# A decoder layer's feed-forward tail: tiles interleaved on VectorE, the last six scaled on ScalarE

## The chip, the core and the metric

The kernel runs on one core of a Trainium2 chip. The metric is the time of one execution in device microseconds; lower is better. All data are float32.

## What is computed

One decoder layer with three parts, each followed by a residual and a normalisation over the 128 features. The input is 32 sequences of 64 tokens of 128 features (`B, S, D = 32, 64, 128`). The first part is self-attention with 16 heads of 64 and a relative position bias, the second a windowed cross-attention with 16 heads of 8, the third a feed-forward in which the last token of each sequence chooses one of 8 experts (256 hidden features each) for the whole sequence. The change lies in the third part and its normalisation:

```python
def _L0_ffn_ref(hidden_states, Wp1, bp1, Wp2, bp2, W1, b1, W2, b2, Wo, bo):
    last = hidden_states[:, -1, :]
    logits = jax.nn.gelu(last @ Wp1 + bp1, approximate=False) @ Wp2 + bp2
    action_probs = jax.nn.softmax(logits, axis=-1)
    sel = jnp.argmax(action_probs, axis=-1)
    w1 = W1[sel]
    w2 = W2[sel]
    h = jax.nn.gelu(jnp.einsum('bsh,bhf->bsf', hidden_states, w1) + b1[sel][:, None, :], approximate=False)
    reasoned = jnp.einsum('bsf,bfh->bsh', h, w2) + b2[sel][:, None, :]
    out = reasoned @ Wo + bo
    return hidden_states + 0.3 * out
x = _layernorm(x + _L0_attn_ref(x, ...), axis=-1)
x = _layernorm(x + _L0_xattn_ref(x, ctx_1024, ctx_1024, mask_BxS2_bf1, ...), axis=-1)
x = _layernorm(x + _L0_ffn_ref(x, ...), axis=-1)
return x
```

with `_layernorm(x) = (x - mean) / sqrt(var + 1e-5)` and no learned scale.

## The kernel before, in words

The 2048 tokens are 16 tiles (`NT`) of 128 tokens, two sequences each. The first two parts run as a software pipeline over tiles (the functions `step`), and the feed-forward begins inside and behind the last step. The sequences are routed in three groups, `GROUPS = ((0, B - 6), (B - 6, 2), (B - 4, 4))`: the first 26 sequences (tiles 0 to 12), then 2 (tile 13), then 4 (tiles 14 and 15). For a group, TensorE computes the logits, VectorE adds the bias and takes the maximum (`route_logits`), ScalarE takes the exponential, for the last group GpSimd does with a power of e (`pexp`, L618), and VectorE takes sum, reciprocal, probabilities and index and writes the chosen experts to `sel` (`route_probs`, `route_index`).

For each tile of the feed-forward:

- Each sequence's expert weights (one block of 514 columns, both matrices and a bias) are copied to the ring `wsel` of `WS = 8` slots: the first sequence's by ScalarE (`choose`, L388), the second's by a DMA on SyncE's queue (`choose1`, L291), which for tiles 14 and 15 is a copy on VectorE (`copy1`, L924).
- TensorE makes the hidden features (`up`, L1110), ScalarE the four GELUs (`gelus`, L378, a ring of `HB = 4`), TensorE the output (`down`, L1335 and L1340).
- VectorE adds 0.3 of it to the residual (`tile_add`, L934, semaphore `y3_ok`), takes statistics (L942), their aggregate (L947) and the variance plus epsilon (L949, `ve3_ok`). GpSimd raises that to the power -0.5 (`ln3`, L596, `rs3_ok`). VectorE then scales the tile (`scale`, L918, `out_ok`), one tile later, between the statistics and the aggregate of the next.
- SyncE stores the tile (`store`, L295) when `out_ok` counts it. Its queue holds, in this order, `store(0)`, the weight transfer for tile 10, `store(1)`, the one for 11, `store(2)`, the one for 12, `store(3)`, the one for 13, and then the other stores.

TensorE works `up` four tiles ahead of `down`. `down(t)` needs the bank that the residual of tile t-4 has read, and `gelus(t)` the ring slot that `down(t-4)` has read. ScalarE's end of the program is `choose(14)`, `gelus(12)`, `choose(15)` and the last GELUs; `choose(14)` and VectorE's `copy1` of tiles 14 and 15 wait for the last group's `sel`. `apart` is a semaphore increment put between a wait and an instruction.

Of the kernel before, what the change touches and what calls it, by code (L numbers as in the profile page):

```python
# [24 lines left out]
ALU = mybir.AluOpType  # L25
ACT = mybir.ActivationFunctionType
AX = mybir.AxisListType.X

B, S, D = 32, 64, 128
TOK = B * S  # L30
P = 128
NT = TOK // P
# [10 lines left out]
EPS = 1e-5  # L43
# [6 lines left out]
LEAD = 3  # L50

GROUPS = ((0, B - 6), (B - 6, 2), (B - 4, 4))

# [13 lines left out]
def build(nc, din, out_dram):  # L69
    with ExitStack() as ctx:  # L70
        def sb(name, shape, dt=F32):
            return ctx.enter_context(nc.sbuf_tensor(name, shape, dt))
# [32 lines left out]
        def v_bank(u):  # L105
# [12 lines left out]
        bias = sb("bias", [P, J, S])  # L118
# [51 lines left out]
        on = sb("on", [P, H, XD])  # L170
        ot = sb("ot", [P, P])
        z2, x2s = sb("z2", [P, D]), sb("x2s", [P, D])
        st1, st2, st3 = (sb(n, [P, 6]) for n in ("st1", "st2", "st3"))
        mv1, mv2 = (sb(n, [P, 2]) for n in ("mv1", "mv2"))
        ve1, ve2, rs1, rs2 = (sb(n, [P, 1]) for n in ("ve1", "ve2", "rs1", "rs2"))
        mv3, ve3, rs3 = sb("mv3", [P, 2, 2]), sb("ve3", [P, 2]), sb("rs3", [P, 2])
        half = sb("half", [P, 1])
        warm = sb("warm", [P, P])
        x2 = sb("x2", [P, TOK])
# [25 lines left out]
            z1_ok st1_ok mv1_ok ve1_ok rs1_ok x1_ok x1b_ok x1t_ps x1t_sb q_ps q_ok  # L205
            s2_ps s2_in s2_mx s2_sub s2_exp pt2_ps pt2_sb pv2_ps corr_ok den_ok rc2_ok on_ok ot_ps ot_sb wox_ps
            z2_ok st2_ok mv2_ok ve2_ok rs2_ok x2_ok x2_keep x2t_ps x2t_sb
            w2_ps w2_sb b2_ps b2_sb ohw_ok oh_ok route_set lg_sub hid_ps hid_sb lg_ps lg_sb lm_ok pexp_ok ls_ok lr_ok prob_ok pm_ok ix_ok ixw0_ok ixw_ok ixr_ok sel_ok
            wsel0_ok wsel1_ok h_ps h_sb f_ps y3_ok st3_ok mv3_ok ve3_ok rs3_ok out_ok out_st""".split()
        s = {n: sem(n) for n in names}  # L210
        wsel1_ld = [sem("wsel1_ld%d" % i) for i in range(WS)]
# [4 lines left out]
        def _(sp):  # L216
# [74 lines left out]
                sp.dma_start(wsel[:, t % WS, 1, :], w12[:, bass.ds(e, WEXP)]).then_inc(wsel1_ld[t % WS], 16)  # L291

            def store(t):
                sp.wait_ge(s["out_ok"], t + 1)
                sp.dma_start(out_dram[t * P:(t + 1) * P, :], x2[:, t * D:(t + 1) * D]).then_inc(s["out_st"], 16)  # L295

            sp.wait_ge(s["sel_ok"], 1)
# [11 lines left out]
        def _(act):  # L309
            A = nc.scalar.activation  # L310
# [57 lines left out]
            def route_exp(g):  # L368
                n = GROUPS[g][1]
                act.wait_ge(s["lm_ok"], g + 1)  # L370
                A(pe_[0:n, :], lg[0:n, :], ACT.Exp, bias=lm[0:n, 0:1]).then_inc(s["pexp_ok"], 1)

            def gelus(t):
                need(act, s["f_ps"], t - HB + 1)
                act.wait_ge(s["h_ps"], t + 1)
                for f in range(FC):
                    for b in range(2):
                        A(ht[:, t % HB, b, f, :], up_bank(t)[:, (b * FC + f) * P + b * S:(b * FC + f) * P + b * S + S],  # L378
                          ACT.Gelu, bias=wsel[:, t % WS, b, O_B1 + f:O_B1 + f + 1]).then_inc(s["h_sb"], 1)
# [143 lines left out]
            choose(14)  # L523
            gelus(12)
            choose(15)
            for t in range(13, NT):
                gelus(t)

        @block.gpsimd  # L530
        def _(pool):
            pl = nc.gpsimd
# [58 lines left out]
                    scale2(t - 1)  # L591
                    keep2(t - 1)

            def ln3(t, c):
                pool.wait_ge(s["ve3_ok"], t + 1)
                pl.tensor_tensor(rs3[:, c:c + 1], ve3[:, c:c + 1], half[:, :], ALU.pow).then_inc(s["rs3_ok"], 1)  # L596

            normalise1(0, 0)
            normalise1(0, 1)
# [5 lines left out]
            step(NT - 2, 0, NP - 1, fill=False)  # L605
            step(NT - 1, 1, NP - 1, nxt=False)

            ln3(0, 0)
            ln3(1, 1)
            ln3(2, 0)  # L610
            scale2(NT - 1)
            ln3(3, 1)
            keep2(NT - 1)
            ln3(4, 0)
            ln3(5, 1)
            pool.wait_ge(s["route_set"], 3)
            pool.wait_ge(s["lg_sub"], 1)
            pl.tensor_tensor(pe_[:, :], ebase[:, :], lg[:, :], ALU.pow).then_inc(s["pexp_ok"], 1)  # L618
            for t in range(6, NT):
                ln3(t, t % 2)  # L620

        @block.vector
        def _(dve):
            v = nc.vector
# [286 lines left out]

            def scale(t):
                c = t % 2
                dve.wait_ge(s["rs3_ok"], t + 1)
                cols = slice(t * D, (t + 1) * D)
                v.tensor_scalar(x2[:, cols], x2[:, cols], mv3[:, c, 0:1], rs3[:, c:c + 1], ALU.subtract, ALU.mult  # L918
                                ).then_inc(s["out_ok"], 1)

            def copy1(t):
# [1 line left out]
                e = dve.value_load(sel[0:1, 2 * t + 1:2 * t + 2], min_val=0, max_val=(E - 1) * WEXP)  # L923
                v.tensor_copy(wsel[:, t % WS, 1, :], w12[:, bass.ds(e, WEXP)]).then_inc(s["wsel1_ok"], 1)  # L924

            def tile(t):
                tile_add(t)
                tile_norm(t)

            def tile_add(t):  # L930
                dve.wait_ge(s["f_ps"], t + 1)
                dve.wait_ge(s["x2_keep"], t + 1)
                cols = slice(t * D, (t + 1) * D)
                v.scalar_tensor_tensor(out=x2[:, cols], in0=down_bank(t), scalar=0.3, in1=x2[:, cols],  # L934
                                       op0=ALU.mult, op1=ALU.add).then_inc(s["y3_ok"], 1)

            def tile_norm(t):
                c = t % 2
                cols = slice(t * D, (t + 1) * D)
                dve.wait_ge(s["y3_ok"], t + 1)  # L940
                apart(dve, s["wait_apart"])
                v.bn_stats(st3[:, :], x2[:, cols]).then_inc(s["st3_ok"], 1)  # L942
                if t:
                    scale(t - 1)
                dve.wait_ge(s["st3_ok"], t + 1)
                apart(dve, s["wait_apart"])
                v.bn_aggr(mv3[:, c, :], st3[:, :]).then_inc(s["mv3_ok"], 1)  # L947
                dve.wait_ge(s["mv3_ok"], t + 1)
                v.tensor_scalar(ve3[:, c:c + 1], mv3[:, c, 1:2], EPS, None, ALU.add).then_inc(s["ve3_ok"], 1)  # L949

            for hh in range(2):
                max2(NT - 1, hh)
# [17 lines left out]
            dve.wait_ge(s["lm_ok"], 3)  # L971
            n = GROUPS[2][1]
            v.tensor_scalar(lg[0:n, :], lg[0:n, :], lm[0:n, 0:1], None, ALU.add).then_inc(s["lg_sub"], 1)
            tile_add(6)
            route_probs(2)
            route_index(2)
            dve.wait_ge(s["sel_ok"], 3)
            copy1(NT - 2)
            copy1(NT - 1)
            route_onehot(2)  # L980
            tile_norm(6)
            for t in range(7, NT):
                tile(t)
            scale(NT - 1)

        @block.tensor
        def _(pe):
# [111 lines left out]
            def up(t):  # L1100
                need(pe, s["h_sb"], 2 * FC * (up_before(t) + 1))
                for f in range(FC):
                    for b in range(2):
                        if f == 0 and b == 0:
                            pe.wait_ge(s["wsel0_ok"], t + 1)
                        elif f == 0 and t < NT - 2:
                            pe.wait_ge(wsel1_ld[t % WS], 16 * (t // WS + 1))
                        elif f == 0:
                            pe.wait_ge(s["wsel1_ok"], t - NT + 3)
                        last = mm(up_bank(t)[:, (b * FC + f) * P:(b * FC + f + 1) * P],  # L1110
                                  wsel[:, t % WS, b, f * P:(f + 1) * P], x2t[:, t * P:(t + 1) * P],
                                  start=True, stop=True)
                last.then_inc(s["h_ps"], 1)
# [261 lines left out]
            route_logits(2, G[:, 0, :])  # L1375
            down(7)
            up(11)
            for t in range(8, NT):
                if t + 4 < NT:
                    if t == 8:  # L1380
                        pe.wait_ge(s["lg_sb"], 3)
                    up(t + 4)
                down(t)

# [52 lines left out]
```

## Time and profile before

| what | value |
| --- | --- |
| time, median of 3 runs | 322.47 us (322.45 to 322.47) |
| the profiled execution | 320.99 us |
| its span, first to last instruction | 319.2 us |
| TensorE matmul busy | 286.9 us, 90% |
| TensorE weight loads busy | 229.5 us, 72% |
| VectorE busy | 242.6 us, 76% |
| ScalarE busy | 193.1 us, 60% |
| GpSimd busy | 103.5 us, 32% |
| mean granted TensorE clock | 0.987 of full |

The profile is one execution, 1.8 us longer than its span. PE is TensorE, PEld its weight loads, DVE VectorE, ACT ScalarE, POOL GpSimd, SP SyncE; a q behind a name is that engine's sequencer or queue. A busy TensorE is not one at its peak, as matmuls overlap. The feed-forward's tail, in which all of the change lies, is the stretch from 283 us on.

### The profile page before, as it was taken

How to read it: one execution, taken by the hardware profiler on the slowest of the kernel's cores; microseconds unless marked ns; L12 is line 12 of the kernel's file. 1: busy time of each engine (PE TensorE's matmuls, PEld its weight loads, DVE VectorE, ACT ScalarE, POOL GpSimd, SP SyncE). 2: the span in 40 equal slices, each digit the busy share in tenths (PEclk: the TensorE clock that was granted, in tenths of full speed). 3: DMA queues.
4: the chain of work that ended last, by engine and by line, in shares of the span. 5: the costliest groups of instructions: out<-in, count | busy, mean ns of one | idle time of the engine just before them, and what ended most of it. 6: DMA issues, size and time to landing. Idle time of an engine off the chain costs nothing.

```text
span 319.2 us, 10448 instructions
## 1 busy us (share of the span) xinstructions
PE 286.9 (90%) x3968; PEld 229.5 (72%) x3968; DVE 242.6 (76%) x669; ACT 193.1 (60%) x417; POOL 103.5 (32%) x164
## 2 busy tenths in 40 slices
PE   6699799999999999999999999999999797999890
PEld 5666677787777777777777777777777576877660
DVE  1477387969796979697969796979697987477585
ACT  3366566666666666666566555665565847698540
POOL 4004223323343334333432343243324132122333
PEclk9799999999999999999999999999999999999997
DMA  7450047000100010001000100010000001522211
GB/s 203 121 137 17 2 138 199 18 2 18 36 17 0 16 33 16 0 16 33 16 0 16 33 16 0 16 33 16 0 16 16 2 0 68 202 77 97 70 45 49
DMA packets 20135, 14.50 MB, mean 45 GB/s; under 512 B 4808, under 2 KB 18128, under 8 KB 20112
## 3 DMA queue, kind: packets, MB, share of 16 engines
q1 hardware_dynamic: 19568, 13.71, 14.2%
q10 hardware_dynamic: 416, 0.29, 0.4%
q8 instruction: 14, 0.23, 0.3%
q0 software_dynamic: 128, 0.20, 0.3%
q14 instruction: 9, 0.07, 0.1%
HBM read 9.45 MB, written 1.06 MB: 33 GB/s over the span
## 4 chain that ended last, share of the span: by engine, by line
PE 50%; DVE 22%; ACT 10%; issue 10%; POOL 3%; DMA 3%; DVEq 1%; ACTq 0%; SPq 0%; POOLq 0%
PE AV L992 8%; PE AV L993 6%; PE AV L994 6%; PE TR L1217 6%; PE SC L1035 5%; PE G L1062 4%; ACT at L414 3%; DVE mx L680 3%; ACT s L341 3%; DMA w<-in_WqT 3%; PE TR L1000 3%; PE TR L1252 2%; DVE s L637 2%; DVE s L685 2%; DVE mx L644 2%
## 5 line engine op out<-in xcount | busy, mean ns | idle before, releaser
L562 POOL TENSOR_TENSOR p<-s,rc 128x512 f32<-128x512 f32 x32 | 33.4, 1042 | 45.5 <-DVE rc L662 45.5
L324 ACT ACTIVATE Y<-AV 128x512 f32<-128x512 f32 x48 | 28.6, 597 | 24.6 <-PE AV L994 23.1
L583 POOL TENSOR_TENSOR rs<-ve,half 128x1 f32<-128x1 f32 x16 | 8.8, 550 | 106.3 <-DVE ve L824 106.3
L1217 PE MATMUL TR<-wo,at 128*64 128x128 f32 x512 | 31.5, 276 | 5.4 <-ACT at L414 5.4
L1217 PEld LDWEIGHTS TR<-wo,at 128*64 128x64 f32 x512 | 27.6, 137 | 9.1 <-ACT at L414 9.1
L1035 PE MATMUL SC<-Y,xts 128*64 128x256 f32 x256 | 31.4, 386 | 2.0 <-DVE s L673 1.3
L992 PE MATMUL AV<-xhi,mhi 128*128 128x256 f32 x96 | 30.0, 313 | 0.0
L993 PE MATMUL AV<-xlo,mhi 128*128 128x256 f32 x96 | 26.9, 280 | 0.0
L994 PE MATMUL AV<-xhi,mlo 128*128 128x256 f32 x96 | 26.8, 279 | 0.0
L328 ACT ACTIVATE V<-AV 128x512 f32<-128x512 f32 x32 | 19.1, 596 | 12.7 <-PE AV L994 12.1
L1035 PEld LDWEIGHTS SC<-Y,xts 128*64 128x64 f32 x256 | 16.8, 136 | 12.3 <-DVE s L673 2.8
L337 ACT ACTIVATE s<-s 128x512 f32<-128x512 f32 x32 | 19.8, 630 | 9.1 <-DVE s L650 9.0
L685 DVE TENSOR_TENSOR s<-s,mx 128x512 f32<-128x512 f32 x32 | 23.1, 762 | 0.0
L637 DVE TENSOR_TENSOR s<-SC,bias 128x512 f32<-128x512 f32 x32 | 20.8, 685 | 3.1 <-PE SC L1035 2.6
L656 DVE TENSOR_REDUCE sm<-s 128x8 f32<-128x512 f32 x32 | 21.6, 676 | 1.1 <-ACT s L337 1.1
L397 ACT ACTIVATE pt<-TR 128x512 f32<-128x512 f32 x32 | 17.4, 595 | 7.9 <-PE TR L1000 7.2
L992 PEld LDWEIGHTS AV<-xhi,mhi 128*128 128x128 f32 x96 | 18.1, 188 | 4.6 <-ACT Y L324 2.7
L553 POOL TENSOR_TENSOR kbd<-ktb,headmask 128x256 f32<-128x256 f32 x32 | 21.2, 684 | 0.0
L1062 PE MATMUL G<-vbd,pt 128*64 128x18 f32 x512 | 17.3, 210 | 4.3 <-ACT pt L346 4.3
L1062 PEld LDWEIGHTS G<-vbd,pt 128*64 128x64 f32 x512 | 16.7, 138 | 5.8 <-ACT pt L346 5.8
L341 ACT ACTIVATE s<-s 128x512 f32<-128x512 f32 x32 | 19.2, 626 | 2.8 <-DVE s L685 2.8
L680 DVE TENSOR_REDUCE mx<-s 128x8 f32<-128x512 f32 x32 | 20.5, 681 | 0.5
(181 smaller groups left out, 736.6 us busy)
## 6 DMA issues: line engine op xcount, KB each, us to landing
wsel<-w SPq DMA_DIRECT2D x14, 257.0 KB, 2.3
ctxt<-in_ctxT SPq DMA_DIRECT2D x8, 128.0 KB, 2.3
xk<-in_x SPq DMA_DIRECT2D x8, 128.0 KB, 2.1
w<-in_W SPq DMA_DIRECT2D x1, 1024.0 KB
wsel<-in_W2T SPq DMA_DIRECT2D x1, 1024.0 KB
out_x<-x SPq DMA_DIRECT2D x16, 64.0 KB, 1.5
xt_in<-in_xTr SPq DMA_DIRECT2D x7, 128.0 KB, 2.4
xts<-in_xT SPq DMA_DIRECT2D x7, 128.0 KB, 2.3
```

Of the source, the lines that this page charges most:

```text
L324: A(Y[:, :, u, :], y_bank(u).rearrange("p (a t) -> p a t", a=2), ACT.Copy).then_inc(s["y_sb"], 1)
L341: A(s2[:, J * hh:J * hh + J], s2[:, J * hh:J * hh + J], ACT.Exp).then_inc(s["s2_exp"], 1)
L562: pl.tensor_tensor(p1[:, js, :, :].rearrange("p j b k -> p (j b) k"), s1[:, js, :, :].rearrange("p j b k -> p (j b) k"), rc1[:, js, :].rea ...
L637: v.tensor_tensor(s1[:, js, :, :], SC[:, hh, :].rearrange("p (j b k) -> p j b k", j=4, b=2), bias[:, js, :].unsqueeze(2).broadcast_to([P, ...
L680: v.tensor_reduce(mx2[:, heads(hh)], s2[:, heads(hh), :], axis=AX, op=ALU.max).then_inc(s["s2_mx"], 1)
L685: v.tensor_tensor(s2[:, heads(hh), :], s2[:, heads(hh), :], wide2(mx2, hh), ALU.subtract).then_inc(s["s2_sub"], 1)
L992: mm(out, lhi, rhi, start=True, stop=False)
L993: mm(out, lhi, rlo, start=False, stop=False)
L994: return mm(out, llo, rhi, start=False, stop=True)
L1035: last = mm(dst[:, :, b, :], xts[:, c * P + b * S:c * P + (b + 1) * S], Y[:, par, 4 * hh:4 * hh + 4, c * P + b * S:c * P + (b + 1) * S], s ...
L1062: last = mm(G[b * S:(b + 1) * S, 0, m * 2 * VW:(m + 1) * 2 * VW], pt2[:, m, b * S:(b + 1) * S], vbd[:, c, b, m, :], start=True, stop=True)
L1217: last = mm(TR[b * S:(b + 1) * S, 0, 0:D], at[:, j, b, :], wo[:, j, :], start=(j == 0), stop=(j == J - 1))
```

## The change

On VectorE a tile's five operations are interleaved with those of its neighbours: residual of tile t, aggregate of t-1, statistics of t, variance of t-1, scaling of t-2. The statistics get two buffers, and mean, variance and factor one column for each tile. The scaling of tiles 10 to 15 (`TA = 10`) moves to ScalarE, as scale and bias of one activation; for it GpSimd computes the bias `nb3`, minus mean times factor, behind each of the last six powers. The scaling of tile 10 stands between the GELUs of tiles 14 and 15. Tiles 6 and 7 stand whole ahead of the last group's probabilities, where only the residual of tile 6 stood. TensorE's `down(8)` to `down(10)` and `up(13)` to `up(15)` change places so that `up(14)` comes behind `down(10)`. GpSimd's powers stand one tile later around the second normalisation's, and that of tile 5 now stands behind `pexp`.

```diff
@@ -50,6 +50,7 @@
 LEAD = 3
 
 
+TA = 10
 GROUPS = ((0, B - 6), (B - 6, 2), (B - 4, 4))
 
 
@@ -170,10 +171,12 @@
         on = sb("on", [P, H, XD])
         ot = sb("ot", [P, P])
         z2, x2s = sb("z2", [P, D]), sb("x2s", [P, D])
-        st1, st2, st3 = (sb(n, [P, 6]) for n in ("st1", "st2", "st3"))
+        st1, st2 = (sb(n, [P, 6]) for n in ("st1", "st2"))
+        st3 = sb("st3", [P, 2, 6])
         mv1, mv2 = (sb(n, [P, 2]) for n in ("mv1", "mv2"))
         ve1, ve2, rs1, rs2 = (sb(n, [P, 1]) for n in ("ve1", "ve2", "rs1", "rs2"))
-        mv3, ve3, rs3 = sb("mv3", [P, 2, 2]), sb("ve3", [P, 2]), sb("rs3", [P, 2])
+        mv3 = sb("mv3", [P, NT, 2])
+        ve3, rs3, nb3 = (sb(n, [P, NT]) for n in ("ve3", "rs3", "nb3"))
         half = sb("half", [P, 1])
         warm = sb("warm", [P, P])
         x2 = sb("x2", [P, TOK])
...
@@ -291,7 +294,10 @@
                 sp.dma_start(wsel[:, t % WS, 1, :], w12[:, bass.ds(e, WEXP)]).then_inc(wsel1_ld[t % WS], 16)
 
             def store(t):
-                sp.wait_ge(s["out_ok"], t + 1)
+                if t < TA:
+                    sp.wait_ge(s["out_ok"], t + 1)
+                else:
+                    sp.wait_ge(s["out2_ok"], t - TA + 1)
                 sp.dma_start(out_dram[t * P:(t + 1) * P, :], x2[:, t * D:(t + 1) * D]).then_inc(s["out_st"], 16)
 
             sp.wait_ge(s["sel_ok"], 1)
@@ -369,6 +375,12 @@
                 n = GROUPS[g][1]
                 act.wait_ge(s["lm_ok"], g + 1)
                 A(pe_[0:n, :], lg[0:n, :], ACT.Exp, bias=lm[0:n, 0:1]).then_inc(s["pexp_ok"], 1)
+
+            def scale(t):
+                act.wait_ge(s["nb3_ok"], t - TA + 1)
+                cols = slice(t * D, (t + 1) * D)
+                A(x2[:, cols], x2[:, cols], ACT.Identity, bias=nb3[:, t:t + 1], scale=rs3[:, t:t + 1]
+                  ).then_inc(s["out2_ok"], 1)
 
             def gelus(t):
                 need(act, s["f_ps"], t - HB + 1)
@@ -523,8 +535,12 @@
             choose(14)
             gelus(12)
             choose(15)
-            for t in range(13, NT):
-                gelus(t)
+            gelus(13)
+            gelus(14)
+            scale(10)
+            gelus(15)
+            for t in range(11, NT):
+                scale(t)
 
 
         @block.gpsimd
@@ -591,9 +607,13 @@
                     scale2(t - 1)
                     keep2(t - 1)
 
-            def ln3(t, c):
+            def ln3(t):
                 pool.wait_ge(s["ve3_ok"], t + 1)
-                pl.tensor_tensor(rs3[:, c:c + 1], ve3[:, c:c + 1], half[:, :], ALU.pow).then_inc(s["rs3_ok"], 1)
+                pl.tensor_tensor(rs3[:, t:t + 1], ve3[:, t:t + 1], half[:, :], ALU.pow).then_inc(s["rs3_ok"], 1)
+                if t >= TA:
+                    pool.wait_ge(s["rs3_ok"], t + 1)
+                    pl.tensor_scalar(nb3[:, t:t + 1], mv3[:, t, 0:1], rs3[:, t:t + 1], -1.0, ALU.mult, ALU.mult
+                                     ).then_inc(s["nb3_ok"], 1)
 
             normalise1(0, 0)
             normalise1(0, 1)
@@ -605,19 +625,18 @@
             step(NT - 2, 0, NP - 1, fill=False)
             step(NT - 1, 1, NP - 1, nxt=False)
 
-            ln3(0, 0)
-            ln3(1, 1)
-            ln3(2, 0)
+            ln3(0)
+            ln3(1)
             scale2(NT - 1)
-            ln3(3, 1)
+            ln3(2)
             keep2(NT - 1)
-            ln3(4, 0)
-            ln3(5, 1)
+            ln3(3)
+            ln3(4)
             pool.wait_ge(s["route_set"], 3)
             pool.wait_ge(s["lg_sub"], 1)
             pl.tensor_tensor(pe_[:, :], ebase[:, :], lg[:, :], ALU.pow).then_inc(s["pexp_ok"], 1)
-            for t in range(6, NT):
-                ln3(t, t % 2)
+            for t in range(5, NT):
+                ln3(t)
 
 
         @block.vector
@@ -912,10 +931,9 @@
 
 
             def scale(t):
-                c = t % 2
                 dve.wait_ge(s["rs3_ok"], t + 1)
                 cols = slice(t * D, (t + 1) * D)
-                v.tensor_scalar(x2[:, cols], x2[:, cols], mv3[:, c, 0:1], rs3[:, c:c + 1], ALU.subtract, ALU.mult
+                v.tensor_scalar(x2[:, cols], x2[:, cols], mv3[:, t, 0:1], rs3[:, t:t + 1], ALU.subtract, ALU.mult
                                 ).then_inc(s["out_ok"], 1)
 
             def copy1(t):
@@ -923,31 +941,36 @@
                 e = dve.value_load(sel[0:1, 2 * t + 1:2 * t + 2], min_val=0, max_val=(E - 1) * WEXP)
                 v.tensor_copy(wsel[:, t % WS, 1, :], w12[:, bass.ds(e, WEXP)]).then_inc(s["wsel1_ok"], 1)
 
-            def tile(t):
-                tile_add(t)
-                tile_norm(t)
-
-            def tile_add(t):
+            def residual3(t):
                 dve.wait_ge(s["f_ps"], t + 1)
                 dve.wait_ge(s["x2_keep"], t + 1)
                 cols = slice(t * D, (t + 1) * D)
                 v.scalar_tensor_tensor(out=x2[:, cols], in0=down_bank(t), scalar=0.3, in1=x2[:, cols],
                                        op0=ALU.mult, op1=ALU.add).then_inc(s["y3_ok"], 1)
 
-            def tile_norm(t):
-                c = t % 2
-                cols = slice(t * D, (t + 1) * D)
+            def statistics3(t):
                 dve.wait_ge(s["y3_ok"], t + 1)
                 apart(dve, s["wait_apart"])
-                v.bn_stats(st3[:, :], x2[:, cols]).then_inc(s["st3_ok"], 1)
-                if t:
-                    scale(t - 1)
+                v.bn_stats(st3[:, t % 2, :], x2[:, t * D:(t + 1) * D]).then_inc(s["st3_ok"], 1)
+
+            def aggregate3(t):
                 dve.wait_ge(s["st3_ok"], t + 1)
                 apart(dve, s["wait_apart"])
-                v.bn_aggr(mv3[:, c, :], st3[:, :]).then_inc(s["mv3_ok"], 1)
+                v.bn_aggr(mv3[:, t, :], st3[:, t % 2, :]).then_inc(s["mv3_ok"], 1)
+
+            def variance3(t):
                 dve.wait_ge(s["mv3_ok"], t + 1)
-                v.tensor_scalar(ve3[:, c:c + 1], mv3[:, c, 1:2], EPS, None, ALU.add).then_inc(s["ve3_ok"], 1)
-
+                v.tensor_scalar(ve3[:, t:t + 1], mv3[:, t, 1:2], EPS, None, ALU.add).then_inc(s["ve3_ok"], 1)
+
+            def tile(t):
+                residual3(t)
+                if t:
+                    aggregate3(t - 1)
+                statistics3(t)
+                if t:
+                    variance3(t - 1)
+                if 2 <= t < TA + 2:
+                    scale(t - 2)
 
             for hh in range(2):
                 max2(NT - 1, hh)
@@ -971,17 +994,18 @@
             dve.wait_ge(s["lm_ok"], 3)
             n = GROUPS[2][1]
             v.tensor_scalar(lg[0:n, :], lg[0:n, :], lm[0:n, 0:1], None, ALU.add).then_inc(s["lg_sub"], 1)
-            tile_add(6)
+            tile(6)
+            tile(7)
             route_probs(2)
             route_index(2)
             dve.wait_ge(s["sel_ok"], 3)
             copy1(NT - 2)
             copy1(NT - 1)
             route_onehot(2)
-            tile_norm(6)
-            for t in range(7, NT):
+            for t in range(8, NT):
                 tile(t)
-            scale(NT - 1)
+            aggregate3(NT - 1)
+            variance3(NT - 1)
 
 
         @block.tensor
@@ -1375,11 +1399,16 @@
             route_logits(2, G[:, 0, :])
             down(7)
             up(11)
-            for t in range(8, NT):
-                if t + 4 < NT:
-                    if t == 8:
-                        pe.wait_ge(s["lg_sb"], 3)
-                    up(t + 4)
+            pe.wait_ge(s["lg_sb"], 3)
+            up(12)
+            down(8)
+            up(13)
+            down(9)
+            down(10)
+            up(14)
+            down(11)
+            up(15)
+            for t in range(12, NT):
                 down(t)
```

The places at which rows move most. VectorE around the last group's probabilities (`ls<-pexp` is their first operation, `lg<-lg,lm` the subtraction that `pexp` waits for; `x<-SC,x` a residual, `x<-x,mv,rs` a scaling), before:

```order
L741 TENSOR_TENSOR lg<-G,bp 4x8
L743 TENSOR_REDUCE lm<-lg 4x1
L973 TENSOR_SCALAR lg<-lg,lm 4x8
L934 SCALAR_TENSOR_TENSOR x<-SC,x 128x128
L748 TENSOR_REDUCE ls<-pexp 4x1
L750 RECIPROCAL lr<-ls 4x1
```

and with the change:

```order
L996 TENSOR_SCALAR lg<-lg,lm 4x8
L948 SCALAR_TENSOR_TENSOR x<-SC,x 128x128
L959 BN_AGGR mv<-st 128x2
L954 BN_STATS st<-x 128x6
L963 TENSOR_SCALAR ve<-mv 128x1
L936 TENSOR_SCALAR x<-x,mv,rs 128x128
L948 SCALAR_TENSOR_TENSOR x<-SC,x 128x128
L959 BN_AGGR mv<-st 128x2
L954 BN_STATS st<-x 128x6
L963 TENSOR_SCALAR ve<-mv 128x1
L936 TENSOR_SCALAR x<-x,mv,rs 128x128
L767 TENSOR_REDUCE ls<-pexp 4x1
```

Between the subtraction and the probabilities there was one operation, now there are ten; the second scaling is that of tile 5.

GpSimd from the last group's power to its end, before (`rs<-ve,half` is `ln3`), ahead of it the start of its program, where the row ISA of L562 stands alone:

```order
L538 MEMSET half 128x1
L539 MEMSET vbd 128x576
L542 MEMSET vbd 64x32 x2
L562 ISA
L562 TENSOR_TENSOR p<-s,rc 128x512 x2
```

```order
L574 TENSOR_TENSOR x<-x2s 128x128
L596 TENSOR_TENSOR rs<-ve,half 128x1 x2
L618 TENSOR_TENSOR pexp<-ebase,lg 128x8
L596 TENSOR_TENSOR rs<-ve,half 128x1 x10
L70 UNCONDITIONAL_BRANCH
```

and the end with the change (`nb<-mv,rs` is the new bias):

```order
L637 TENSOR_TENSOR pexp<-ebase,lg 128x8
L612 TENSOR_TENSOR rs<-ve,half 128x1 x6
L615 ISA
L615 TENSOR_SCALAR nb<-mv,rs 128x1
L612 TENSOR_TENSOR rs<-ve,half 128x1
```

The last two rows then stand in turn to the end, six `nb` in all. The six powers behind `pexp` are those of tiles 5 to 10. A row ISA stands ahead of the first `nb` and ahead of no later one; GpSimd has no TENSOR_SCALAR anywhere else.

## Rows read from the trace of the kernel before

**Rows 1.** The waits from 297 us on: in total, times, longest.

```profile
POOL rs L596 <- DVE ve L949: 12.2, 11, 4.8
```

**Rows 2.** TensorE: tile 12's first product, the last ones of tiles 13 to 15.

```profile
297.95 1.06 PE L1110 MATMUL G<-x2t,wsel 128*128 128x128 f32 x8
308.45 0.66 PE L1340 MATMUL AV<-wsel,ht 128*64 128x128 f32 x8
309.40 0.66 PE L1340 MATMUL SC<-wsel,ht 128*64 128x128 f32 x8
310.40 0.66 PE L1340 MATMUL SC<-wsel,ht 128*64 128x128 f32 x8
```

**Rows 3.** VectorE in order of time, from one residual to the next: start, length.

```profile
312.27 0.29 DVE L934 SCALAR_TENSOR_TENSOR x<-AV,x 128x128 f32<-128x128 f32 x1
312.70 0.29 DVE L942 BATCH_NORM_STATS2 st<-x 128x6 f32<-128x128 f32 x1
313.00 0.35 DVE L918 TENSOR_SCALAR x<-x,mv,rs 128x128 f32<-128x128 f32 x1
313.26 0.17 DVE L947 BATCH_NORM_AGGREGATE mv<-st 128x2 f32<-128x6 f32 x1
313.47 0.15 DVE L949 TENSOR_SCALAR ve<-mv 128x1 f32<-128x1 f32 x1
313.56 0.29 DVE L934 SCALAR_TENSOR_TENSOR x<-SC,x 128x128 f32<-128x128 f32 x1
```

**Rows 4.** The end, in order of time: GpSimd's last power, VectorE's last two operations.

```profile
316.27 0.55 POOL L596 TENSOR_TENSOR rs<-ve,half 128x1 f32<-128x1 f32 x1 [0.74 <-DVE ve L949]
316.04 0.15 DVE L949 TENSOR_SCALAR ve<-mv 128x1 f32<-128x1 f32 x1
316.86 0.34 DVE L918 TENSOR_SCALAR x<-x,mv,rs 128x128 f32<-128x128 f32 x1 [0.67 <-POOL rs L596]
```

**Rows 5.** VectorE around the last two routes, in order of time, with GpSimd's `pexp`.

```profile
292.94 0.35 DVE L735 TENSOR_SCALAR x2s<-z,mv,rs 128x128 f32<-128x128 f32 x1
295.14 0.24 DVE L934 SCALAR_TENSOR_TENSOR x<-AV,x 128x128 f32<-128x128 f32 x1
297.54 0.14 DVE L741 TENSOR_TENSOR lg<-G,bp 4x8 f32<-4x8 f32 x1
297.90 0.22 DVE L973 TENSOR_SCALAR lg<-lg,lm 4x8 f32<-4x8 f32 x1
298.27 1.65 POOL L618 TENSOR_TENSOR pexp<-ebase,lg 128x8 f32<-128x8 f32 x1
299.95 0.15 DVE L748 TENSOR_REDUCE ls<-pexp 4x1 f32<-4x8 f32 x1 [1.63 <-POOL pexp L618]
303.81 0.28 DVE L942 BATCH_NORM_STATS2 st<-x 128x6 f32<-128x128 f32 x1
```

**Rows 6.** SyncE's queue, in order of time, and the DMAs' landing.

```profile
292.73 0.34 SPq L295 DMA_DIRECT2D out_x<-x  x1
293.76 0.50 SPq L291 DMA_DIRECT2D wsel<-w  x1
wsel<-w SPq DMA_DIRECT2D x3, 257.0 KB, 2.3
```

**Rows 7.** ScalarE: a copy of 128x128, one tile's GELUs, a table load.

```profile
276.62 0.28 ACT L351 ACTIVATE ot<-G 128x128 f32<-128x128 f32 x1 [0.68 <-PE G L1068]
280.36 0.93 ACT L378 ACTIVATE ht<-TR,wsel 128x64 f32<-128x64 f32 x4
281.49 1.28 ACT L500 ACT_TABLE_LOAD   x1
```

**Rows 8.** GpSimd: two small memsets, the second waiting for the first.

```profile
4.26 0.35 POOL L542 MEMSET vbd<- 64x32 f32 x2
```

**Rows 9.** GpSimd's line 562, and its first operation in order of time.

```profile
L562 POOLq MODIFY_POOL_CONFIG  x2: 6/6/6, 4.5 to 4.6; - x2
23.25 1.04 POOL L562 TENSOR_TENSOR p<-s,rc 128x512 f32<-128x512 f32 x1 [18.64 <-DVE rc L662]
```

More of the change, by code:

```diff
@@ L207, in build @@
             z2_ok st2_ok mv2_ok ve2_ok rs2_ok x2_ok x2_keep x2t_ps x2t_sb
-            w2_ps w2_sb b2_ps b2_sb ohw_ok oh_ok route_set lg_sub hid_ps hid_sb lg_ps lg_sb lm_ok pexp_ok ls_ok lr_ok prob_ok pm_ok ix_ok ixw0_ok ixw_ok ixr_ok sel_ok
+            w2_ps w2_sb b2_ps b2_sb ohw_ok oh_ok nb3_ok out2_ok route_set lg_sub hid_ps hid_sb lg_ps lg_sb lm_ok pexp_ok ls_ok lr_ok prob_ok pm_ok ix_ok ixw0_ok ixw_ok ixr_ok sel_ok
             wsel0_ok wsel1_ok h_ps h_sb f_ps y3_ok st3_ok mv3_ok ve3_ok rs3_ok out_ok out_st""".split()
```

## The prediction

> **What bounds the kernel now.** I read the table of waits of the tail first [rows 1]: GpSimd's `rs` waits for VectorE's `ve`, tile by tile, 12.2 us in all. The engines' orders of time come next, and TensorE's says that its last product ends at 311.06 [rows 2], long before the last tile is scaled. VectorE's and GpSimd's say how the two are tied. One tile costs VectorE 1.29 us [rows 3]: from the start of its residual (L934) 0.43 to the statistics, 0.30 to the scaling of the tile ahead, 0.26 to the aggregate, 0.21 to the variance, 0.09 to the next residual. The 0.43 and the 0.21 hold waits of VectorE for its own last result. The scaling starts 0.04 us after GpSimd's `rs` has ended, so the 0.55 us power on GpSimd lies in the loop too [rows 4]. After the last variance (316.04) come the power, the scaling, which ends at 317.20, and the last store; the span ends at 319.2 [rows 4]. What counts is when the last scaled tile exists, 317.20 now.
>
> **VectorE, interleaved.** The new order is residual t, aggregate t-1, statistics t, variance t-1, scaling t-2. The aggregate sits in the 0.43 after the residual, the variance 0.21 after the statistics (the scaling's record of 0.35 holds VectorE for 0.26 to 0.27, some 0.08 less than its length [rows 3]; so the statistics' 0.29 for 0.21 once nothing is waited for), then 0.09, then the scaling's 0.26. That is 0.99 us a tile, and 0.73 without a scaling, which is what tiles 12 to 15 have.
>
> **VectorE up to the last route.** Up to tile 3 VectorE waits for TensorE between tiles. That tile, right ahead of `x2s`, ends some 0.23 earlier by the same steps, so `x2s` and the second route's index chain start at 292.71 in place of 292.94. The chain takes 2.20 to the next residual [rows 5], so tile 4 starts at 294.91, tile 5 at 295.90, and the logits at 296.89 in place of 297.54. The subtraction comes 0.36 later, at 297.25; its result reaches GpSimd 0.31 after its start (0.22 of its own and the 0.09 that stand between a variance's end and its power), so GpSimd's `pexp` runs from 297.56 to 299.21 (now 298.27 to 299.92).
>
> **Two tiles under that wait.** VectorE now idles 1.63 us for `pexp` [rows 5]. Tiles 6 and 7 stand there in the change: residual 6 at 297.39, residual 7 at 298.38, and the scaling of tile 5 would be due at 299.11. But its `rs` is the power queued on GpSimd behind `pexp`: 299.23 to 299.78. So the scaling runs at 299.82 and the probabilities at 300.08, 0.13 later than the 299.95 of now. The route is not quicker, but two tiles are done. Tile 8 starts 0.13 after the 303.81 at which tile 6's statistics stand now, at 303.94; then tile 9 at 304.93, tile 10 at 305.92, tile 11 at 306.91. The variance of tile 10, now inside tile 11, is issued 0.64 later, at 307.55; GpSimd has it 0.23 later and ends its power at **308.33**.
>
> **SyncE's queue.** The scaling of tile t comes a tile later, and SP's stores stand between its weight transfers: store 2 is ahead of the transfer for tile 12 [rows 6]. Scaling 2 then ends at 295.97, the store goes out at 296.01 (292.73 now), the transfer some 1.06 later at 297.07, and its data are there 2.3 later, at 299.4. TensorE reaches tile 12's first product at 297.95 and waits some 1.2 us for them, with everything queued behind. The next transfer lands at 301.0, when TensorE gets there. From 301.15 on I lay out TensorE's pieces at 0.95 for a `down` (308.45 to 309.40) and 1.05 for an `up` [rows 2]: down 10 done at 304.1, up 15 at 307.15, down 15 at 310.95, against 311.06 now. The cost of that edit is nothing at the end, but VectorE's gain cannot get past 311.0.
>
> **ScalarE.** Six scalings of 128x128 at the 0.28 of its nearest row, the copy `ot` [rows 7]; the far end is a table load (1.28) ahead of them, but the program has none there. Its first one stands ahead of tile 15's GELUs, so it queues what TensorE's last product needs. That hurts only if `nb` of tile 10 is late.
>
> **GpSimd: `nb`, and what stands ahead of it.** The operation itself has no row. It lies between the 0.15 of a small memset [rows 8] and the 0.55 of the 128x1 power [rows 4]; I take 0.29, the geometric middle. A wait for its own result costs 0.06 at most (the two memsets, each of which waits for the one ahead, take 0.35 together: 0.05 between them). So a tile costs GpSimd 0.55 + 0.06 + 0.29 = 0.90 us. [...]
>
> [...]
>
> **The sum.** The first `nb` starts at 308.33 + 6.9 = 315.23. Five more tiles at 0.90 and the last `nb` of 0.29 end at 320.02. ScalarE's last scaling runs from 320.06 to 320.34. Nothing else is later: tile 15's GELUs run from about 315.9 to 316.8 (four take 0.93 [rows 7]), TensorE's last product ends near 317.2, and tile 15's variance 1.1 later at 318.3, ahead of GpSimd's turn for it at 319.1. 320.34 against 317.20 is 3.14 us more. The profiled execution took 320.99 us, its span 319.2 and 1.8 around it; the median of the runs is 322.47, 1.5 above it, and I carry the difference over: 322.47 + 3.1 = **325.6 us**, slower by 1.0%.
>
> [...]
>
> **Numbers.** Forecast, a reload of some 4 to 10 us: 0.80. Rival (a) 0.12, (b) 0.05, (c) 0.02, other 0.01; (d) is inside the cases. The range goes from a reload of 4.4 us (323.1) to one of 8.9 with `nb` at its dear end (329.2). That leaves out (a), (b) and (c), 2 in 10. A measurement of this kernel can tell 0.2%, 0.65 us, from no change. Slower by more than that: 0.81; faster by more: 0.17; within it: 0.02.
>
> **What the changed profile would show.** Two records MODIFY_POOL_CONFIG on the line of `nb` at about 307.6 to 308.4, then GpSimd idle for 6 to 7 us up to its first `nb`; ScalarE idle just as long ahead of its first scaling, TensorE idle from about 310 to 316 ahead of its last product; then `rs` and `nb` in turn at 0.90 a tile, and the last scaling at about 320. Of the other steps: VectorE's tiles at 0.99 us; its scaling of tile 5 right behind a power that follows `pexp`; and TensorE waiting 1.2 us at tile 12's first product for a DMA. The forecast is wrong if the first `nb` starts within 3.8 us of the power ahead of it, whatever the rest does; it is wrong in size if `nb` is not near 0.29 or if VectorE's tiles stay above 1.1 us, which would move 308.33 by half a microsecond.

## The result, and the profile after

The change made the kernel **faster: 319.4 us against 322.2**, a ratio of 0.9921 with a 95% interval from 0.9896 to 0.9946. The same kernel measured again, beside eleven runs of the kernel before, gave 318.8 against 321.8 and the same 0.9921 [0.9890, 0.9952]. The gain is 0.8%, small but clear of the noise. The forecast was 325.6, slower. What came is the case that the chances call rival (a) and give 0.12: what stands between the sixth power and the first `nb` costs nothing, and the steps of the forecast without its 6.9 us end at 319.4 us. That this was hit to the digit is partly luck, as shown further down. The other letters there are a cost of 1.3 to 2.6 us (b), the whole 18.6 us of idle time of [rows 9] (c), and a `nb` of 0.55 us (d).

One execution of the changed kernel took 326.75 us, and it is the one that was profiled first: TensorE's clock fell behind 302 us (granted 1.00 of full from 283 to 302 us, 0.65 from there to 303, 0.50 from 303 to 322). All rows of this section are from a second profile of the changed kernel (x1_again, 318.7 us, span 316.9), in which it did not fall while TensorE worked (1.00 from 283 to 311.7 us).

The forecast hung on one price, that of the row ISA ahead of the first `nb`, which the forecast's chances and this text call the reload: the call `load_library`, put in by hand, leaves the same kind of records (z2_same_library_six_times, two for each call). What it does in GpSimd no trace shows. Here is the line of `nb` (each instruction's count, shortest, median and longest in ns, first and last start in us), and GpSimd in order of time around it:

```profile
L615 POOLq MODIFY_POOL_CONFIG  x2: 1/1/1, 308.4 to 308.5; - x2
```

```profile
307.90 0.58 POOL L612 TENSOR_TENSOR rs<-ve,half 128x1 f32<-128x1 f32 x1 [0.36 <-DVE ve L963]
308.58 0.26 POOL L615 TENSOR_SCALAR nb<-mv,rs 128x1 f32<-128x1 f32 x1
...
313.50 0.55 POOL L612 TENSOR_TENSOR rs<-ve,half 128x1 f32<-128x1 f32 x1
314.15 0.26 POOL L615 TENSOR_SCALAR nb<-mv,rs 128x1 f32<-128x1 f32 x1
```

The two records are there, at the place and time forecast (307.6 to 308.4). But the first bias starts 0.10 us behind its power's end, exactly as the last one does (313.50 + 0.55 to 314.15), which has no such record ahead of it. GpSimd is busy up to 308.48, so there is no idle time either under which a reload could hide. The reload cost nothing. The bias takes 0.26 us (forecast 0.29) and a tile on GpSimd 0.87 to 0.96.

VectorE in order of time: one tile of the new order, then the last residual and the last operation of its program:

```profile
305.15 0.29 DVE L948 SCALAR_TENSOR_TENSOR x<-AV,x 128x128 f32<-128x128 f32 x1
305.35 0.17 DVE L959 BATCH_NORM_AGGREGATE mv<-st 128x2 f32<-128x6 f32 x1
305.58 0.29 DVE L954 BATCH_NORM_STATS2 st<-x 128x6 f32<-128x128 f32 x1
305.79 0.14 DVE L963 TENSOR_SCALAR ve<-mv 128x1 f32<-128x1 f32 x1
305.85 0.34 DVE L936 TENSOR_SCALAR x<-x,mv,rs 128x128 f32<-128x128 f32 x1
306.10 0.28 DVE L948 SCALAR_TENSOR_TENSOR x<-SC,x 128x128 f32<-128x128 f32 x1
...
311.77 0.29 DVE L948 SCALAR_TENSOR_TENSOR x<-SC,x 128x128 f32<-128x128 f32 x1 [0.17 <-PE SC L1364]
...
312.86 0.15 DVE L963 TENSOR_SCALAR ve<-mv 128x1 f32<-128x1 f32 x1
```

These answer to [rows 3] and [rows 4]. A tile takes 0.95 us in place of 1.29. Before, the last residual started 3.8 us behind the end of TensorE's last product (311.06 in [rows 2]):

```profile
314.84 0.29 DVE L934 SCALAR_TENSOR_TENSOR x<-SC,x 128x128 f32<-128x128 f32 x1
```

Now it waits for that product: it is the releaser. Ahead of the last route:

```profile
299.28 0.14 DVE L963 TENSOR_SCALAR ve<-mv 128x1 f32<-128x1 f32 x1
300.13 0.35 DVE L936 TENSOR_SCALAR x<-x,mv,rs 128x128 f32<-128x128 f32 x1 [0.71 <-POOL rs L612]
300.39 0.14 DVE L767 TENSOR_REDUCE ls<-pexp 4x1 f32<-4x8 f32 x1
```

The scaling of tile 5 waits 0.71 us for the power queued behind `pexp`, as foreseen, and the probabilities start at 300.39 against 299.95 in [rows 5]; the whole profile stands about 0.45 us later than that of before at this place. TensorE in order of time:

```profile
298.41 0.94 PE L1134 MATMUL TR<-x2t,wsel 128*128 128x128 f32 x6 [0.53 <-DMA wsel<-w]
...
299.76 0.94 PE L1134 MATMUL G<-x2t,wsel 128*128 128x128 f32 x6 [0.19 <-DMA wsel<-w]
...
311.06 0.66 PE L1364 MATMUL SC<-wsel,ht 128*64 128x128 f32 x8
```

It waits for two weight transfers and ends at 311.72, against 311.06 in [rows 2], 0.45 of which is that same offset. ScalarE's first scaling, the GELUs of tile 15 behind it, and its last scaling:

```profile
308.88 0.49 ACT L382 ACTIVATE x<-x,nb,rs 128x128 f32<-128x128 f32 x1 [1.99 <-POOL nb L615]
309.28 0.91 ACT L390 ACTIVATE ht<-TR,wsel 128x64 f32<-128x64 f32 x4
...
314.45 0.49 ACT L382 ACTIVATE x<-x,nb,rs 128x128 f32<-128x128 f32 x1 [0.38 <-POOL nb L615]
```

The scaling takes 0.49 us there, not the 0.28 of [rows 7]. The last tile is scaled at 314.94, against 317.20.

**A measure for the tail.** The profiled executions reach the feed-forward's tail at times up to 2 us apart. To compare kernels by one profile each, I count from the start of the last residual of the second part (`z<-G,x1b` of tile 15) to the end of TensorE's last product, to the end of the last scaling and to the end of the span. The mark before, and in x1_again:

```profile
290.65 0.29 DVE L720 TENSOR_TENSOR z<-G,x1b 128x128 f32<-128x128 f32 x1 [0.89 <-PE G L1073]
291.10 0.29 DVE L739 TENSOR_TENSOR z<-G,x1b 128x128 f32<-128x128 f32 x1 [1.11 <-PE G L1097]
```

Both start 0.52 us behind the start of the product that they wait for, so VectorE's new order doesn't move the mark. In the other profiles it lies between 290.11 (x3_vector_scales_all) and 292.31 (z1_real_reload).

### The profile page after: what moved, and what is told of

Same layout as the page of the kernel before. It is cut to its first block, busy times and chain, and to the rows that moved or that the text cites. A ratio compares the mean times of both kernels' runs of the same rounds, so it can differ in the third digit from the quotient of the medians.

```text
span 324.9 us, 10456 instructions
## 1 busy us (share of the span) xinstructions
PE 296.6 (91%) x3968; PEld 236.3 (73%) x3968; DVE 239.0 (74%) x663; ACT 196.2 (60%) x423; POOL 105.4 (32%) x170
## 4 chain that ended last, share of the span: by engine, by line
PE 55%; DVE 18%; ACT 10%; issue 8%; DMA 3%; POOL 3%; SPq 1%; ACTq 1%; DVEq 1%; POOLq 0%
PE AV L1016 8%; PE AV L1017 6%; PE AV L1018 6%; PE TR L1241 5%; PE SC L1059 5%; PE G L1086 4%; ACT at L426 3%; DVE mx L699 3%; ACT s L347 3%; PE TR L1024 3%; PE TR L1276 2%; DVE s L656 2%; DVE s L704 2%; DMA w<-in_WqT 2%; DVE mx L663 2%
```

## The experiments

All times in one table: the median of 5 or more executions (z1_real_reload has one), the ratio to the kernel before, measured in the same batch, with its 95% interval, and the three lengths from one profile each. The runs whose names begin with x are one batch, those with y and z a second, those with w a third.

| kernel | us | ratio | TensorE's last | last scaling | end |
| --- | --- | --- | --- | --- | --- |
| before | 321.4 to 322.2 | 1 | 20.41 | 26.55 | 28.53 |
| x1_again, the change | 318.84 | 0.9921 [0.9890, 0.9952] | 20.62 | 23.84 | 25.81 |
| x2_transfers_first | 317.76 | 0.9877 [0.9850, 0.9903] | 19.58 | 22.80 | 24.77 |
| x3_vector_scales_all | 317.16 | 0.9868 [0.9839, 0.9897] | 20.73 | 23.12 | 25.09 |
| x4_no_two_tiles | 319.16 | 0.9918 [0.9886, 0.9950] | 20.58 | 23.80 | 25.77 |
| y1_both | 317.43 | 0.9871 [0.9844, 0.9897] | 19.46 | 22.04 | 24.02 |
| y2_scaling5_behind_route | 316.66 | 0.9846 [0.9820, 0.9873] | 19.26 | 21.65 | 23.62 |
| z1_real_reload | 332.34 | one execution | 33.02 | 36.24 | 38.2 |
| z2_same_library_six_times | 319.03 | 0.9925 [0.9901, 0.9949] | 20.65 | 23.99 | 25.96 |
| w1_interleaving_alone | 318.36 | 0.9898 [0.9878, 0.9918] | 20.62 | 23.00 | 24.98 |
| w2_gelus_ahead_of_scaling | 319.49 | 0.9930 [0.9915, 0.9944] | 20.65 | 23.88 | 25.85 |
| w3_old_matmul_order | 318.56 | 0.9898 [0.9880, 0.9917] | 20.67 | 23.06 | 25.03 |
| w4_transfers_later | 321.44 | 1.0008 [0.9984, 1.0032] | 22.74 | 25.96 | 27.94 |

The two measures can be set side by side. What a kernel gains on the one before by the medians of its batch and what it gains by the end of the tail differ by 0.55 us at most, with one exception: x3_vector_scales_all gains 4.6 us by the medians and 3.4 by the tail. Its median is the odd one, so the kernels built on it are compared by their tails below.

### The price of a reload

**x1_again** is the changed kernel as it stands.

> The changed kernel once more, for a profile at full clock. [...] Rival B (the reload costs several us at times, which is what the 326.75 us run shows): some executions near 325 us with a gap ahead of the first bias. Rival C (the long run is TensorE's clock alone): executions between 319 and 327 go with the granted clock of the run, and the gap ahead of the first bias is 0.1 us in all.

The two records stand at 308.4 to 308.5, and the gap ahead of the first bias is 0.10 us. The last scaling ended at 314.94, 0.84 later than the 314.1 that the forecast's steps give without the 6.9 us; but this execution is 0.45 us later at the mark already, and ScalarE's scaling takes 0.21 more than the 0.28 counted on. None of its six executions was long (320.56 us at most), so the long time didn't come back. The profile of the 326.75 us execution speaks against rival B:

```profile
311.95 0.58 POOL L612 TENSOR_TENSOR rs<-ve,half 128x1 f32<-128x1 f32 x1 [2.91 <-DVE ve L963]
312.63 0.27 POOL L615 TENSOR_SCALAR nb<-mv,rs 128x1 f32<-128x1 f32 x1
```

The gap is 0.10 us there too.

**z1_real_reload** puts one more GpSimd operation between the power of tile 10 and its bias, a broadcast into a tile that nobody reads:

```diff
...
+                if t == TA:
+                    pl.partition_broadcast(pbc[:, :], half[:, :])
                 if t >= TA:
                     pool.wait_ge(s["rs3_ok"], t + 1)
```

> [...] Rival (no reload costs anything on this chip): within 1 us of x1_again.

332.34 us, in one execution, 13.5 over x1_again, so the rival is wrong. There are two records ahead of the broadcast (L615) and two ahead of the first bias (L618). GpSimd's records on the two lines (as above), and its order of time:

```profile
L615 POOLq MODIFY_POOL_CONFIG  x2: 4/4/4, 309.7 to 309.7; - x2
L618 POOLq MODIFY_POOL_CONFIG  x2: 107/108/108, 315.8 to 315.8; - x2
```

```profile
309.10 0.58 POOL L613 TENSOR_TENSOR rs<-ve,half 128x1 f32<-128x1 f32 x1 [0.37 <-DVE ve L966]
315.54 0.28 POOL L615 PARTITION_BROADCAST pbc<-half  x1 [5.86 <-issue]
322.97 0.25 POOL L618 TENSOR_SCALAR nb<-mv,rs 128x1 f32<-128x1 f32 x1 [7.15 <-issue]
```

The gap ahead of the broadcast is 5.86 us, the one between it and the first bias 7.15. The same `nb` row stands behind 0.10 us in x1_again, with two records of the same name ahead of it. How much of the two gaps is the reload's and how much the broadcast's, and what GpSimd does in them, isn't shown. The records are nearly as empty as those of the change (4 and 108 ns against 1): what differs is the gap behind them.

**z2_same_library_six_times** calls `load_library` by hand, with the name `standard`, ahead of each of the last six powers:

```diff
...
             def ln3(t):
+                if t >= TA:
+                    pl.load_library(standard)
                 pool.wait_ge(s["ve3_ok"], t + 1)
```

> [...] Rival (a small price per reload that the one of the change hides): 0.5 us or more per reload, 3 us in all.

```profile
L613 POOLq MODIFY_POOL_CONFIG  x12: 1/10/15, 308.5 to 314.5; - x12
```

```profile
311.42 0.27 POOL L618 TENSOR_SCALAR nb<-mv,rs 128x1 f32<-128x1 f32 x1
311.74 0.55 POOL L615 TENSOR_TENSOR rs<-ve,half 128x1 f32<-128x1 f32 x1
```

Twelve records on the line of the calls by hand, two for each, and none on the line of `nb` (L618), where x1_again has two: with `load_library(standard)` named ahead of it, the compiled program has none of its own there. Between a bias and the next power there are 0.05 us with a reload in it, as many as in x1_again without one. The tail is 0.15 us longer than x1_again's, for six reloads. The rival had 3 us. So the two runs stand apart: **0.05 to 0.10 us where the reload stands between a power and a bias (x1_again, z2), and 5.86 and 7.15 us where it stands ahead of the broadcast and behind it (z1, one execution)**. The reason for the difference is not shown.

### Where the gain comes from

**w1_interleaving_alone** leaves of the change only the interleaving. ScalarE's six scalings and GpSimd's biases are gone (VectorE scales all tiles), tile 6's residual alone stands ahead of the route, and TensorE has its old loop back (not shown again). GpSimd's powers stay one tile later, as the order on VectorE asks:

```diff
-TA = 10
+TA = NT
...
             gelus(14)
-            scale(10)
             gelus(15)
-            for t in range(11, NT):
-                scale(t)
...
-            tile(6)
-            tile(7)
+            residual3(6)
             route_probs(2)
...
             route_onehot(2)
-            for t in range(8, NT):
+            aggregate3(5)
+            statistics3(6)
+            variance3(5)
+            scale(4)
+            for t in range(7, NT):
                 tile(t)
...
             aggregate3(NT - 1)
             variance3(NT - 1)
+            scale(NT - 2)
+            scale(NT - 1)
```

> The kernel before with the interleaving on VectorE alone (with it the scaling two tiles late and the buffers): no scaling on ScalarE, no bias on GpSimd, only tile 6's residual ahead of the route, TensorE's order as before. Theory A: the interleaving takes VectorE's tile from 1.29 to 0.95 us and that is nearly the whole gain, since TensorE is the next bound at once: 317.2 to 317.9 us, within 0.5 of x3_vector_scales_all. Rival (each part adds its share): 319.5 us or more.

0.9898, and a tail of 24.98 us, 3.55 shorter than before and 0.83 shorter than the change's. VectorE has the change's pace, 0.95 us from one residual to the next:

```profile
304.94 0.29 DVE L945 SCALAR_TENSOR_TENSOR x<-AV,x 128x128 f32<-128x128 f32 x1
305.89 0.28 DVE L945 SCALAR_TENSOR_TENSOR x<-AV,x 128x128 f32<-128x128 f32 x1
```

The median is 0.5 above the expected band and 1.2 above x3_vector_scales_all's, where 0.5 was allowed; the tail is 0.11 us from x3_vector_scales_all's. So theory A holds by the tail: the interleaving is the whole gain. That it is more than the change kept of it is shown by the tail alone, as the two intervals overlap.

**x3_vector_scales_all** takes back only the move to ScalarE (the first, second and last pieces of the diff above).

> The last six tiles are scaled by VectorE again, so GpSimd has no bias to compute (and no reload) and ScalarE no scaling; the interleaving, the two tiles ahead of the route and TensorE's order stay. Theory A: VectorE pays 0.26 us more for tiles 12 to 15 but waits for TensorE there anyway; behind tile 15's variance stand only the power (0.55) and a scaling (0.35) in place of power, bias and ScalarE's scaling: last scaling about 313.5, 0.6 to 0.8 us before x1_again, so 318.7. Rival (the move to ScalarE is what made the kernel faster): 321 us or more.

0.9868, 0.72 us less tail than the change, as expected; the median of 317.16 is lower than the 318.7 expected. Its last rows of VectorE:

```profile
312.05 0.15 DVE L960 TENSOR_SCALAR ve<-mv 128x1 f32<-128x1 f32 x1
312.37 0.35 DVE L933 TENSOR_SCALAR x<-x,mv,rs 128x128 f32<-128x128 f32 x1 [0.17 <-POOL rs L609]
312.88 0.35 DVE L933 TENSOR_SCALAR x<-x,mv,rs 128x128 f32<-128x128 f32 x1 [0.17 <-POOL rs L609]
```

From the start of the last variance to the last scaled tile it is 1.18 us (312.05 to 313.23). In the change it is 2.08 (312.86 to 314.94): the bias of tile 14 ahead of the power of tile 15, its own bias, and ScalarE's 0.49 for VectorE's 0.35. So moving the scaling **costs** about 0.7 us, by the tail.

**x4_no_two_tiles** undoes only the placing of tiles 6 and 7 (the third and fourth pieces), **w3_old_matmul_order** takes x3_vector_scales_all and puts TensorE's old loop back, and **w2_gelus_ahead_of_scaling** swaps two calls on ScalarE:

```diff
             gelus(14)
-            scale(10)
             gelus(15)
-            for t in range(11, NT):
+            for t in range(10, NT):
                 scale(t)
```

> Only the residual of tile 6 stands ahead of the last route's probabilities, as before; all else as changed. Theory A: the probabilities start at about 299.2 since no scaling waits for the power behind the exponential (300.1 in the changed kernel), VectorE reaches tile 8 some 0.9 us later, and TensorE hides most of that: 319.4 to 319.9 us. Rival (the two tiles are the gain): 321 us.

> x3_vector_scales_all with TensorE's order of before. Theory A: TensorE waits for the second transfer anyway and does the same work behind it: within 0.3 us of x3_vector_scales_all, 317.2. Rival (its order is what lets the tail fit): 318 or more.

> The changed kernel with tile 15's GELUs ahead of ScalarE's first scaling. Theory A: in x1_again those GELUs ended at 310.2 and TensorE began tile 15's last product at 310.7, so the order costs nothing: within 0.3 us of x1_again's 318.8. Rival (ScalarE's scaling delays TensorE): 0.5 us less or more.

The tails answer all three: 25.77 and 25.85 against the change's 25.81, and 25.03 against x3_vector_scales_all's 25.09. By the medians x4 is 0.3 us over the change (a little under its band), w2 0.65 and w3 1.4 over its base. The last two were measured in another batch than their bases, and both are over the bands expected; w3's 318.56 even lies where its rival put it (318 or more). Their intervals overlap those of their bases, and w3's base is the kernel with the odd median, so the medians alone leave them unclear. By the tails none of the three edits moves the end by as much as 0.1 us. In x4 the last route does come earlier, as expected (`ls<-pexp` 8.51 us behind the mark in place of 9.29), and the end doesn't follow: TensorE, with its waits for transfers, is the bound.

### The queue that carries the transfers

**x2_transfers_first** lets SyncE issue each weight transfer one store earlier:

```diff
-            for t in range(WS + 1):
+            for t in range(WS + 2):
                 choose1(t)
             for t in range(NT):
-                if t + WS + 1 < NT - 2:
-                    choose1(t + WS + 1)
+                if t + WS + 2 < NT - 2:
+                    choose1(t + WS + 2)
                 store(t)
```

> SyncE issues each weight transfer one store earlier, so those of tiles 12 and 13 no longer wait for the scaling of tiles 2 and 3. Theory D (the 1.2 us in which TensorE waits for tile 12's weights is mostly covered, but the clock falls behind it): TensorE's wait at tile 12's first product is gone, the clock is at 0.986 or more in all executions, the median is 0.3 to 0.8 us lower than x1_again, about 318.9, and its spread within 0.5 us. Rival E (the clock falls for another reason): the same spread as x1_again, down to clocks of 0.98 and under in some executions.

0.9877, 1.1 us under x1_again's median (0.3 to 0.8 were expected), and TensorE's last product and the end both come 1.04 us earlier; no wait for a transfer is left. The two waits in x1_again come to 0.72 us as recorded; from the first product of tile 11 to the `down` behind tile 12's it is 3.23 us there and 2.32 here, and the products of tile 13 are 0.13 shorter. The clock half of theory D is not borne out: four of the six executions had 0.983, no better than the change's, and they spread over 1.6 us.

**w4_transfers_later** puts the store ahead of the transfer in that loop instead, on the changed kernel.

> The changed kernel with each weight transfer of tiles 9 to 13 one store later still, so TensorE waits for more of them, about 1 to 2 us each. Theory D (the waits let the granted clock fall in some executions): more executions with a clock under 0.975 and times over 325 us, beside a floor of about 321. Rival E (the one long execution of the changed kernel had another reason): a tight group near 321 with clocks of 0.98 and more.

Twelve executions, 1.0008 [0.9984, 1.0032]: by the medians the whole gain is gone, by the tail all but 0.6 us of it. TensorE waits for three transfers between 297 and 303 us, and its last product is 2.12 us later, as is the end:

```profile
297.76 0.94 PE L1134 MATMUL TR<-x2t,wsel 128*128 128x128 f32 x6 [0.91 <-DMA wsel<-w]
300.55 0.94 PE L1134 MATMUL TR<-x2t,wsel 128*128 128x128 f32 x6 [0.35 <-DMA wsel<-w]
302.61 0.94 PE L1134 MATMUL G<-x2t,wsel 128*128 128x128 f32 x6 [0.90 <-DMA wsel<-w]
```

No execution had a mean clock under 0.978, so more waiting did not bring the fall of the clock back. Nor does one long wait: TensorE's longest ahead of the fall in the 326.75 us execution (first line) is as long as the one in x3_vector_scales_all (second line), whose granted clock was 1.00 of full from 283 us to the end of the last product at 310.84.

```profile
300.27 0.94 PE L1134 MATMUL G<-x2t,wsel 128*128 128x128 f32 x6 [1.24 <-DMA wsel<-w]
298.12 0.94 PE L1133 MATMUL TR<-x2t,wsel 128*128 128x128 f32 x6 [1.24 <-DMA wsel<-w]
```

What let the clock fall in that one execution stays open.

**y1_both** puts x2's and x3's edits together, and **y2_scaling5_behind_route** moves the scaling of tile 5 behind the last route as well:

```diff
-                if 2 <= t < TA + 2:
+                if 2 <= t < TA + 2 and t != 7:
                     scale(t - 2)
...
             route_onehot(2)
+            scale(5)
             for t in range(8, NT):
```

> VectorE scales all tiles and SyncE's transfers go one store earlier. In x1_again TensorE lost 0.53 and 0.19 us to the transfers and pushed tile 15's residual to 311.77; VectorE's own pace of 0.95 us from tile 8 at 304.26 gives 310.9. Theory A: 0.6 to 0.9 us under x3_vector_scales_all's profile, median about 316.5. Rival: the two savings are the same one, and it is no faster than x3_vector_scales_all.

> y1_both with the scaling of tile 5 moved behind the last route, so the probabilities no longer wait for the power behind the exponential. Theory A: VectorE's wait there, 0.71 us, shrinks to near 0, the last expert numbers come 0.6 to 0.7 us earlier, and so does all of VectorE's rest: 0.4 to 0.7 us under y1_both. Rival: TensorE is the bound by then and it is within 0.2 us of y1_both.

y1_both's tail is 1.07 us shorter than x3's, but its median is no lower (317.43 and 317.16, in two batches, the second being the odd median): by the profiles the savings add (1.04 and 0.72 expected, 1.79 measured), by the medians that is not shown. y2's median is 0.77 below y1's in the same batch, its tail 0.40. VectorE's wait there is what is left of `pexp`:

```profile
300.18 0.15 DVE L764 TENSOR_REDUCE ls<-pexp 4x1 f32<-4x8 f32 x1 [0.20 <-POOL pexp L634]
```

It is the fastest of all, **316.7 us, 0.9846 [0.9820, 0.9873]**, and beats both kernels; against y1 alone the intervals overlap.

## Why the prediction was wrong, step by step

**The step that failed is the price of the reload.** The sum put 6.9 us between the power and the first bias of tile 10. It was my estimate, the geometric middle of 2.56 (two of ScalarE's table loads [rows 7]) and 18.6 (GpSimd's idle time behind the two records at its start [rows 9]), and no run shows it. The gap measured 0.10 us, which is that of a bias without a reload, so the reload's part is 0. Everything that followed from it (`nb` 15 at 320.02, tile 15's GELUs at 316, the last product at 317) fell with it. The trace of before could not price it, since 18.6 us of idle time stand behind it there, and I gave an end without it only 0.12. The 6 ns of its records [rows 9] would not have decided it either: in z1_real_reload records of 4 and 108 ns stand ahead of 5.86 and 7.15 us, in z2_same_library_six_times records of 1 to 15 ns ahead of 0.05.

**What was right.** VectorE's tile: 0.99 forecast, 0.95 measured, mostly because the scaling follows the variance after 0.06 in place of 0.09. The time of the first reload: 307.6 to 308.4 forecast, 308.4 to 308.5 measured. The stall of tile 5's scaling behind `pexp`: forecast 299.11 to 299.82, measured 0.71 us of wait. The bias: 0.29 against 0.26. Rival (a): no gap, and an end set by TensorE, VectorE and the pairs on GpSimd. Its number is partly luck. Without the 6.9 us the forecast's steps put the last residual at 311.1, the start of its statistics at 311.5 and the last variance at 312.2; GpSimd's pair of tile 14 takes it to 312.9, that of tile 15 to 313.8, and ScalarE ends at 314.1 in place of 317.20. That is 3.1 us saved on 322.47, the median of three runs; measured were 2.8 saved on 322.17, the median of six, and both make 319.4. By the tail the last scaling comes 2.7 us earlier.

**Smaller misses.** ScalarE's scaling takes 0.49, not 0.28. The step from the subtraction's start to `pexp` was put at 0.31, where [rows 5] themselves show 0.37 (297.90 to 298.27); it measured 0.36. TensorE's last product, without the 6.9 us, was to end at 310.95, 20.30 us from the mark; it is 20.62. The wait for the transfers is there, but spread: 0.53 us at tile 11's first product, which the forecast left out, and 0.19 at tile 12's, in place of 1.2 at tile 12's alone (and the forecast's own times, 297.95 and 299.4, give 1.45). And "nothing at the end" was wrong: with VectorE quicker TensorE is the bound, and the late transfers are 1.04 us of the end (x2_transfers_first).

## What to carry to other kernels

Ask of an instruction without a price not only what it may cost but whether it costs that where it stands: here the same kind of record was followed by 0.05 to 0.10 us between a power and a bias and by 5.86 and 7.15 us around a broadcast, and its own length, 1 to 108 ns, told next to nothing of that. Breaking a chain of small dependent operations on VectorE by interleaving neighbours took 26% off each tile's time and was worth all of the gain, until the next engine was the bound; the move of work to an idle engine, which looked like the second half of the change, added two steps behind the last tile and cost 0.7 us. When a result comes later on one engine, look at every queue in which something waits for it: here moving the weight transfers one store ahead gave 1 us, and moving them one store back took nearly the whole gain away.

## What I had not expected of the hardware

The reload: 0.05 us between two operations with it in between (z2_same_library_six_times), against 5.86 and 7.15 us on the two sides of a broadcast (z1_real_reload). ScalarE's activation with a scale and a bias per partition, from a tile of `x2` to itself, took 0.49 us for 128x128 (x1_again), where a copy of the same size out of TensorE's `G` took 0.28 [rows 7]; the runs don't say which of the differences costs the time. GpSimd's two-step multiplication of one column took 0.26 us, half of a power's 0.55 (x1_again).
